# The mixer's coefficient transposes and bias product as units of the expert stream, the bias in fp16

### Which function is being tuned?

```python
def _L1_ffn_ref(x, expert_weights, expert_biases, mixer_w, mixer_b):
    B, S, D_IN, D_OUT, K = (4, 2048, 256, 256, 8)
    logits = jnp.einsum('bsi,ki->bsk', x, mixer_w) + mixer_b
    coeffs = jax.nn.softmax(logits, axis=-1)
    expert_out = jnp.einsum('bsi,koi->bsko', x, expert_weights)
    y = jnp.einsum('bsk,bsko->bso', coeffs, expert_out)
    y = y + jnp.einsum('bsk,ko->bso', coeffs, expert_biases)
    return y
...
x = x + _L1_gnn_ref(adj, _layernorm(x, axis=-1), L1_gnn_W1, L1_gnn_att_src1, L1_gnn_att_dst1, L1_gnn_b1, L1_gnn_W2, L1_gnn_att_src2, L1_gnn_att_dst2, L1_gnn_b2)
x = x + _L1_ffn_ref(_layernorm(x, axis=-1), L1_ffn_expert_weights, L1_ffn_expert_biases, L1_ffn_mixer_w, L1_ffn_mixer_b)
```

### Which lines change?

The transposes of the coefficients of both graphs become one unit (`TURN`) of the expert stream on TensorE, behind unit 2. The bias products become two units, one for each graph, behind unit 5 and unit 13; they take fp16 operands, with the high and low parts of coefficients and biases laid out at partitions 0, 32, 64 and 96, so that one matmul gives all four cross products. Units 0 and 1 wait for the shifted logits in place of the first sum. VectorE makes the parts of the coefficients, and adds a bias unit to `acc` by one operation of 128x512; the first operation of a row tile takes `x2` as its addend. ScalarE copies the turned coefficients behind the exponentials of j = 0. New buffers of setup and counts of waits that follow from the rest are left out below.

```diff
--- before.py
+++ after.py
...
@@ -245,7 +246,9 @@
         mix = pair("mix", [P, NT, EM])
         mixs = pair("mixs", [P, NT])
         coef_low = pair("coef_low", [P, NT, EM])
-        coefT = pair("coefT", [P, NT, P])
+        coefT = sb("coefT", [P, 2, NT, P], F16)
+        coef_full = pair("coef_full", [P, NT, EM])
+        coef_hi = pair("coef_hi", [P, NT, EM], F16)
         acc = pair("acc", [P, NT, D])
 
 
...
@@ -340,9 +343,15 @@
             "z3_ready", "z3_turned", "z3_hi_ready", "z3_lo_ready"))
         logits_made, shifted, mexp_done, coef_ready = (events2(s) for s in (
             "logits_made", "shifted", "mexp_done", "coef_ready"))
-        coef_turned, coefT_ready, mixb_made, acc_ready = (events2(s) for s in (
-            "coef_turned", "coefT_ready", "mixb_made", "acc_ready"))
-        experts_made, experts_used = event("experts_made", 16), event("experts_used", 16)
+        coef_turned, coefT_ready = event("coef_turned"), event("coefT_ready")
+        experts_made, experts_used = event("experts_made", 18), event("experts_used", 18)
+        TURN, BIAS0, BIAS1 = "turn", 16, 17
+        units = [0, 1, 2, TURN, 3, 4, 5, BIAS0, *range(6, 14), BIAS1, 14, 15]
+        summed = [m for m in units if m is not TURN]
+
+        def used_after(m):
+
+            return summed.index(m) + 1
         out_stored = [e.go_on(STEPS) for e in z_stored]
 
         def near(i, g, d):
@@ -421,7 +430,8 @@
                              ):
                 sp.dma_start(dst, src).then_inc(weights2_in, 16)
             sp.wait_ge(zeros_ready, 4)
-            sp.dma_start(eb_sb[0:EM, :], expert_b).then_inc(weights2_in, 16)
+            for a in range(4):
+                sp.dma_start(eb_sb[32 * a:32 * a + EM, :], expert_b).then_inc(weights2_in, 16)
 
 
             sp.wait_ge(s_step, BM_TOP)
...
@@ -732,12 +742,14 @@
                         nc.scalar.activation(mix[g][:, :, :], mix[g][:, :, :], ACT.Exp).then_inc(mexp_done[g].sem, 1)
                 if s is not None:
                     keep_xl(1, 1).then_inc(xl_kept_1[1].sem, 1)
-                if e is not None:
-                    for g in range(2):
-                        act.wait_ge(coef_turned[g].sem, coef_turned[g].now(e))
-                        nc.scalar.copy(coefT[g][:, :, :], bank[g][:, 0:2 * P].rearrange("p (t n) -> p t n", t=NT))\
-                            .then_inc(coefT_ready[g].sem, 1)
+                def keep_coefs():
+                    act.wait_ge(coef_turned.sem, coef_turned.now(e))
+                    nc.scalar.copy(coefT[:, :, :, :],
+                                   bank[units.index(TURN) % 2].rearrange("p (g t n) -> p g t n", g=2, t=NT))\
+                        .then_inc(coefT_ready.sem, 1)
+
                 if s is None:
+                    keep_coefs()
                     return
                 act.wait_ge(cols_kept[0].sem, cols_kept[0].now(s))
                 relu_part(s, 0, 0)
@@ -756,6 +768,8 @@
                         nc.scalar.copy(probsT[(j - 1) % 2][:, 2:4, :, :], turned(1)).then_inc(turn_kept2_a.sem, 1)
                     if j < 4:
                         exps2(s, j % 2, j // 2)
+                    if j == 0 and e is not None:
+                        keep_coefs()
                     if j >= 2:
                         act.wait_ge(h_turned[g].sem, h_turned[g].now(s, k + 1))
                         nc.scalar.activation(hT[g][:, :, k * P:k * P + P],
@@ -965,18 +979,37 @@
             ins.then_inc(s_mm, 1)
 
             pe.wait_ge(weights2_ready, 2)
-            pe.wait_ge(weights2_in, 11 * 16)
+            pe.wait_ge(weights2_in, 14 * 16)
             pe.wait_ge(s_step, BM_NEW)
-            def experts(e, m):
+            def expert_unit(e, at):
+                m, to = units[at], bank[at % 2]
+                if at < 2:
+                    pe.wait_ge(shifted[at].sem, shifted[at].now(e))
+                elif units[at - 2] is TURN:
+                    pe.wait_ge(coefT_ready.sem, coefT_ready.now(e))
+                else:
+                    pe.wait_ge(experts_used.sem, experts_used.now(e, used_after(units[at - 2])))
+                if m is TURN:
+                    for g in range(2):
+                        pe.wait_ge(coef_ready[g].sem, coef_ready[g].now(e))
+                    for g in range(2):
+                        for t in range(NT):
+                            ins = nc.tensor.transpose(to[:, (g * NT + t) * P:(g * NT + t) * P + P], coef[g][:, t, :],
+                                                      ident[:, :])
+                    ins.then_inc(coef_turned.sem, 1)
+                    return
+                if m >= BIAS0:
+                    pe.wait_ge(coefT_ready.sem, coefT_ready.now(e))
+                    for t in range(NT):
+                        ins = nc.tensor.matmul(to[:, t * D:t * D + D], coefT[:, m - BIAS0, t, :], eb_parts[:, :],
+                                               start=True, stop=True)
+                    ins.then_inc(experts_made.sem, 1)
+                    return
                 g, t, two = m // 8, m % 8 // 4, m % 4
-                if m < 2:
-                    pe.wait_ge(acc_ready[m].sem, acc_ready[m].now(e))
-                if m >= 2:
-                    pe.wait_ge(experts_used.sem, experts_used.now(e, m - 1))
                 n = 0
                 for w, zt in ((ew_hi, z3_hi), (ew_hi, z3_lo), (ew_lo, z3_hi)):
                     for c in range(KD):
-                        ins = nc.tensor.matmul(bank[m % 2][:, :], zt[g][:, c, t * P:t * P + P],
+                        ins = nc.tensor.matmul(to, zt[g][:, c, t * P:t * P + P],
                                                w[:, c, two * 2 * D:two * 2 * D + 2 * D], start=(n == 0), stop=(n == 5))
                         n += 1
                 ins.then_inc(experts_made.sem, 1)
@@ -990,10 +1023,12 @@
                 unit = [0]
 
                 def ex(n=1):
-                    for _ in range(n):
-                        if e is not None:
-                            experts(e, unit[0])
-                            unit[0] += 1
+                    if e is None:
+                        return
+                    while n or unit[0] < len(units) and units[unit[0]] in (TURN, BIAS0, BIAS1):
+                        n -= units[unit[0]] not in (TURN, BIAS0, BIAS1)
+                        expert_unit(e, unit[0])
+                        unit[0] += 1
 
                 def source_rows(dst, src):
 
@@ -1064,19 +1099,6 @@
                         ins.then_inc(logits_made[g].sem, 1)
                 if s is not None:
                     w1_product(1, 1)
-                if e is not None:
-                    for g in range(2):
-                        pe.wait_ge(coef_ready[g].sem, coef_ready[g].now(e))
-                        for t in range(NT):
-                            ins = nc.tensor.transpose(bank[g][:, t * P:t * P + P], coef[g][:, t, :], ident[:, :])
-                        ins.then_inc(coef_turned[g].sem, 1)
-                if e is not None:
-                    for g in range(2):
-                        pe.wait_ge(coefT_ready[g].sem, coefT_ready[g].now(e))
-                        for t in range(NT):
-                            ins = nc.tensor.matmul(bank2(g)[:, t, :], coefT[g][:, t, :], eb_sb[:, :],
-                                                   start=True, stop=True)
-                        ins.then_inc(mixb_made[g].sem, 1)
                 if s is None:
                     ex(16)
                     return
...
@@ -1362,6 +1384,11 @@
 
             def mixer_parts():
                 setup(nc.vector.tensor_scalar(b1_b[:, :], b1_b[:, :], 1.0, None, ALU.add))
+                setup(nc.vector.tensor_scalar(eb_parts[:, :], eb_sb[:, :], SPLIT, None, ALU.mult))
+                for at in (32, 96):
+                    setup(nc.vector.scalar_tensor_tensor(out=eb_parts[at:at + 32, :], in0=eb_sb[at:at + 32, :],
+                                                         scalar=SPLIT, in1=eb_parts[at:at + 32, :], op0=ALU.mult,
+                                                         op1=ALU.subtract))
                 for full, hi, lo in ((mw_sb, mw_hi, mw_lo), (watt, watt_hi, watt_lo), (w1_sb, w1_hi, w1_lo)):
                     parts(full, hi, lo)
 
...
@@ -1524,20 +1551,31 @@
                 unit = [0]
 
                 def ex(n=1):
-                    for _ in range(n):
-                        if e is None:
-                            return
-                        m = unit[0]
+                    if e is None:
+                        return
+                    while n or unit[0] < len(summed) and summed[unit[0]] >= BIAS0:
+                        m = summed[unit[0]]
                         unit[0] += 1
+                        if unit[0] > 1:
+                            v.wait_ge(experts_used.sem, experts_used.now(e, unit[0] - 1))
+                        v.wait_ge(experts_made.sem, experts_made.now(e, unit[0]))
+                        made = bank[units.index(m) % 2]
```

(49 more changed lines are left out.)

### What does the profiler show before the change?

One profiled execution on the slowest core, in us unless ns is written; L12 is line 12 of the kernel. 1 busy time (PEld: TensorE's weight loads), 2 busy tenths in 40 slices (PEclk: granted clock), 3 DMA queues, 4 the chain that ended last, 5 costly groups with the idle time before them and its releaser, 6 DMA issues.

```text
span 1920.9 us, 40676 instructions
## 1 busy us (share of the span) xinstructions
PE 1615.0 (84%) x13504; PEld 1189.9 (62%) x13504; DVE 1450.3 (75%) x4436; ACT 1058.2 (55%) x3028; POOL 420.6 (22%) x312
## 2 busy tenths in 40 slices
PE   4999999999999610578899899889889989988997
PEld 3788888888888500366566556656556655665663
DVE  3899989999989588347866866776786686677666
ACT  2787877777878310245545544554554554455450
POOL 1111111111111010421322232232132223123210
PEclk8999999999999655689999999999999999999998
DMA  2212122212121130110110110111011011011000
GB/s 72 66 62 76 60 70 67 73 64 73 63 69 48 51 123 10 66 33 7 39 44 5 44 38 5 44 38 32 17 38 44 5 44 38 11 38 38 22 6 17
DMA packets 85508, 84.56 MB, mean 44 GB/s; under 512 B 6528, under 2 KB 84360, under 8 KB 85208
## 3 DMA queue, kind: packets, MB, share of 16 engines
q1 hardware_dynamic: 85176, 83.22, 13.5%
q0 software_dynamic: 288, 0.79, 0.1%
HBM read 58.26 MB, written 25.72 MB: 44 GB/s over the span
## 4 chain that ended last, share of the span: by engine, by line
PE 41%; DVE 35%; issue 13%; ACT 8%; DVEq 1%; POOL 1%; DMA 1%; POOLq 0%; SPq 0%; ACTq 0%
PE work L812 8%; PE big L979 7%; PE big L812 6%; DVE probs L1507 5%; DVE masked L1248 4%; PE big L842 4%; DVE probsT_lo L1211 3%; PE big L823 3%; DVE acc L1537 3%; DVE hpre L1624 2%; DVE z L1206 2%; DVE stats L1196 2%; PE big L1077 2%; PE turn L855 2%; PE big L806 2%
## 5 line engine op out<-in xcount | busy, mean ns | idle before, releaser
L1537 DVE SCALAR_TENSOR_TENSOR acc<-big,coef_low,acc 128x256 f32<-128x256 f32 x512 | 246.7, 482 | 114.9 <-PE big L979 104.0
L630 ACT ACTIVATE probs<-masked,negmax 128x256 f32<-128x256 f32 x512 | 253.7, 510 | 30.0 <-DVE negmax L1248 30.0
L1248 DVE CUSTOM_DVE_ANT_0 masked<-big,mask_nm 128x256 f32<-128x256 f32 x512 | 186.3, 420 | 31.7 <-issue 11.6
L812 PE MATMUL work<-xl,probsT 128*128 128x128 f32 (+1 forms) x1280 | 192.1, 305 | 2.4 <-ACT probsT L756 1.5
L812 PEld LDWEIGHTS work<-xl,probsT 128*128 128x128 f32 x1280 | 175.5, 198 | 17.7 <-ACT probsT L756 4.1
L588 POOL TENSOR_TENSOR wide_masked<-wide,mask_ds 128x1024 f32<-128x1024 f32 x64 | 149.8, 2352 | 160.7 <-DVE negmax L1507 129.4
L611 ACT ACTIVATE probs<-probs,negmax 128x256 f32<-128x256 f32 x320 | 158.9, 499 | 36.7 <-DVE negmax L1507 36.2
L1211 DVE SCALAR_TENSOR_TENSOR probsT_lo<-turn,probsT_hi 128x512 f16<-128x512 f32 x256 | 164.4, 684 | 16.6 <-ACT probsT_hi L620 16.1
L1507 DVE CUSTOM_DVE_ANT_0 probs<-wide_masked,relu 128x256 f32<-128x256 f32 x320 | 140.2, 488 | 40.1 <-ACT relu L686 35.4
L979 PE MATMUL big<-ew_hi,z_hi 128*128 128x512 f16 x512 | 152.8, 380 | 15.7 <-DVE acc L1537 13.8
L506 POOL TENSOR_TENSOR rstd<-var,minus_half 128x2 f32<-128x2 f32 x64 | 45.1, 704 | 541.6 <-DVE var L1202 541.5
(11 more groups left out here) (246 smaller groups left out, 3660.2 us busy)
## 6 DMA issues: line engine op xcount, KB each, us to landing
x_in<-in_x_dram SPq DMA_DIRECT2D x32, 256.0 KB, 2.7
adj_in<-in_adj_dram SPq DMA_DIRECT2D x32, 256.0 KB, 2.9
x_keep<-in_x_dram SPq DMA_DIRECT2D x32, 256.0 KB, 2.7
x_dram<-x SPq DMA_DIRECT2D x32, 256.0 KB, 2.2
z_dram<-z SPq DMA_DIRECT2D x32, 256.0 KB, 2.2
z<-z_dram SPq DMA_DIRECT2D x32, 256.0 KB, 4.2
adj_in<-in_adj_t_dram SPq DMA_DIRECT2D x32, 256.0 KB, 4.3
x_keep<-x_dram SPq DMA_DIRECT2D x32, 256.0 KB, 2.9
```

Source lines behind the costliest of these rows:

```text
L630: ins = nc.scalar.activation(probs[u % 2][:, k, :], masked[u % 2][:, k, :], ACT.Exp, bias=negmax[g][:, u, k:k + 1], scale=-1.0, accum_out= ...
L812: ins = nc.tensor.matmul(dst, lhs(c), rhs(c), start=(c == 0), stop=(c == chunks - 1))
L1248: ins = nc.vector.tensor_tensor_reduce(masked[u % 2][:, k, :], big4(0 if u == 0 else 1)[:, k, :], mask_nm[g][:, k % 2, :], -1.0, -2 * MASK ...
L1537: ins = nc.vector.scalar_tensor_tensor(out=acc[g][:, t, :], in0=bank[m % 2][:, b * D:b * D + D], scalar=coef_low[g][:, t, 2 * two + b:2 * ...
```

### How long did it take before?

| | before |
|---|---|
| time, median of 3 runs | 1920.87 us (1918.32 to 1924.47) |
| the profiled execution, its own time | 1922.66 us |
| its span | 1920.9 us |
| TensorE (PE) busy | 1615.0 us (84%) |
| TensorE weight loads (PEld) busy | 1189.9 us (62%) |
| VectorE (DVE) busy | 1450.3 us (75%) |
| ScalarE (ACT) busy | 1058.2 us (55%) |
| GpSimd (POOL) busy | 420.6 us (22%) |
| fp32 bias product, 128 records (L1077) | 45.1 us |
| expert products, 3 x 512 (L979) | 457.4 us |
| expert sums, 512 (L1537) | 246.7 us |

### Did it help?

Slower: a run takes 0.7% more time than it did.

| | before | after |
|---|---|---|
| time, median | 1920.17 us (5 runs, 1915.45 to 1924.47) | 1934.27 us (5 runs, 1929.78 to 1935.21) |
| ratio, 95% interval | | 1.007 (1.0049 to 1.0091) |
| span of the profiled execution | 1920.9 us | 1933.4 us |
| TensorE busy | 1615.0 us | 1597.2 us |
| VectorE busy | 1450.3 us | 1461.5 us |

A forecast was written before the change was run, and what follows sets the result against it. A chain of small waits, not TensorE, was taken to hold the step. Head gain and bank wait about cancel; bias units +18 us over 15 steps, clock -10 and +13, end -3: +18 us, 1939 us, range 1916 to 1957.

The forecast's parts named there:

- TensorE's saved work is worth nothing by itself: Second loop: fp16 bias saves about 1.5 us of TensorE, but a chain of small waits holds the step there.
- The head of the step gets shorter: Up to the first row maxima: about 1.2 us earlier; the clock's fall during the bias gone, worth about 10 us.
- The first bias unit costs 0.6 us a step: Later expert stream: its addition of 0.69 us comes before the next graph's activations, on the path: 0.6 us.
- The second costs 0.6 us a step: Later expert stream: the second bias unit makes unit 14 wait for the sum of unit 13: 0.6 us.
- The turn's place in the two banks costs 1.3 us a step: Expert stream: unit 3 must wait until VectorE has added up unit 2; one unit more behind that wait, 1.3 us.
- the new gap another 13 us in all through the clock: TensorE idle about 4.5 us between units 1 and 2; a clock fall there hits unit 2 and the turn: +13 us.
- The last step gives back 3 us: End of the run, where the bias takes 3.74 us before the last 16 units: gives back 3 us.

### Why was the prediction right, and where three of its terms were not?

The kernel takes 14.1 us more (1934.27 against 1920.17 us), 1939 us had been forecast. The main cause is that the two units with the expert biases stand in the stream of expert products, at places where the rest of the step waits for them: with both left out and all else kept, the changed kernel took 1913.50 us, 20.8 us less and less than the kernel before. What the shorter head of the step (the part up to the first row maxima) gained was meanwhile mostly lost to the half clock of TensorE and to the place of the coefficients' transposes (the turn) in the two banks.

Steps in which the clock stayed up show the balance. They are 67.44 us long before the change. With the bias units left out, the clock held by unused matmuls and the turn in a bank of its own they are 66.41 us, so the new order without the bias gains 1.03 us. The bias units add 1.41 us to that (67.82 us), and the turn's place in the banks another 0.65 us (68.47 us). The clock takes about as much from either kernel: holding it made a step of the changed one 0.76 us shorter, and the mean step before the change is 0.78 us above 67.44 us. The head's losses can be removed in place of the bias units as well: with the clock held and the turn in its own bank, bias units included, the kernel took 1909.48 us.

- **TensorE's saved work is worth nothing by itself**: right. Its busy time fell by 18 us, and its waits for VectorE's sums ahead of the expert products rose from 14 to 74 us over the run.
- **The head of the step gets shorter**: right. 1.2 us a step had been forecast, and some 10 us in all for the steps in which the clock fell during the fp32 bias product; together that is 1.9 us a step. The first row maxima start 1.9 us earlier on average, and 1.1 us earlier than in those steps of the kernel before in which the clock stayed up.
- **The first bias unit costs 0.6 us a step, by VectorE's addition of 0.69 us ahead of the activations of the second graph**: right in the mean. Between the activations of the two graphs the changed kernel loses 0.64 us. It is 0.82 us against the steps in which the kernel before had no fall of the clock there (7.08 against 6.26 us). With the addition cut to 8 columns (in the kernel with the gap filled and the turn in its own bank) 0.52 us of it came back, and 1909.48 us became 1902.22 us; with the unit left out, all of it. What makes up the other 0.3 us was not separated.
- **The second costs 0.6 us a step, since unit 14 then waits for the sum of unit 13**: right, 0.59 us. It stayed when the additions were cut, and was gone when the units were left out; unit 14 then started 0.50 us after the transposes ahead of it, in place of 1.04 us.
- **The turn's place in the two banks costs 1.3 us a step, and the new gap another 13 us in all through the clock**: both are real, but both were mis-sized, and this step failed in adding them up. They hide each other. With 17 unused matmuls in the gap the clock stayed up and the kernel took 1922.13 us, 12.1 us less. Only then did the banks matter: with the turn in a bank of its own as well, 1909.48 us, another 12.7 us, or 0.70 us a step in place of 1.3. With that bank but the gap left idle it was 1932.66 us, nothing beyond noise. So the clock alone costs 1.44 us a step, 22 us in all in place of 13, and the banks add next to nothing to it. Of the lead of 1.9 us a step 1.5 us were lost by the start of the activations, where I had reckoned 2.2 us (1.3 us and 13 us over 15 steps).
- **The last step gives back 3 us**: wrong, it took 0.8 us more. The term left out the bias units there. Without them this step took 27.7 us, 2.5 us less than before the change (30.2 us); with them 31.0 us. The turn and the two bias units each put a wait of 0.7 to 0.95 us in a stream that has nothing else to do.

So 1939 us came within 5 us partly by luck: the losses at the head were reckoned some 10 us too high and the last step 4 us too low. The mechanism of the two bias units, the larger part of the loss at full clock, was right. The step was also taken as 66 us long; it is 68.2 us on average, which enters no term.

The clock isn't what sets the two kernels apart. It also fell in the kernel before, in nine of its 15 steps: six of them without a fall are 67.4 us long, and seven with a fall 68.9 to 69.5 us. Against those of 67.4 us the changed kernel with its clock held still has 68.47 us in its undisturbed steps, 1.03 us more; with it free the two means, 69.11 and 68.22 us, differ by 0.9 us. The kernel before with its clock held was not run. The Trainium skill describes this fall (TensorE: Matmul & The Clock Gate, under "HAM oscillation — how this bites in real kernels"): a wait in every turn of a loop lets the clock fall there every time. The traces of the changed kernel agree: a wait of 4.4 us in 14 of the 15 steps and of 3.5 us in the last of them, and PEclk 0.50 within it or right behind it in all 15.

### What carries over to other kernels?

Before a small product is moved into a stream of units that alternate between two buffers, ask which unit then waits for its neighbour in place of the one before that, and what stands behind its addition on the other engine. Here two units, each of 0.39 us of matmuls and 0.69 us of addition, cost 1.05 us a step at the places where they were put, and 1.4 us in steps at full clock. And work that fills one hole can open a longer one behind it: follow the engine to its next wait, and look at the granted clock there, before the filled hole is booked as gain. Two losses that lie in the same stretch of the same engine must not simply be added: here they were worth 1.44 and 0.70 us a step one at a time, and 1.46 us together.

### What did the runs show of the hardware?

- In the kernel before the clock fell in nine of the 15 steps although TensorE's longest wait for the coefficients was 2.4 us (2.0 us in most steps): eight times at the head of a step, and three times some 20 us later, behind a wait of 1.7 to 1.8 us. With a wait of 4.4 us (3.5 us in the last) it fell in all 15.
- Seventeen matmuls of 512 columns that compute nothing of use took 3.83 us a step of idle time and made the changed kernel 12.1 us faster, by the clock alone: PEclk is 1.00 from 1000 to 1880 us. It did not hold everywhere: with the same matmuls, the turn in its own bank and no bias units the clock fell in five of 15 steps, behind a wait of 1.67 us later in the step.
- In the changed kernel an operation of VectorE on 16 elements a partition (L1611) took 1.95 us, and in the same step 0.17 us for the other graph. It ended at 1351.47, and GpSimd's two masks of the step, 4.66 us from 1346.78, ended at 1351.44. The Trainium skill (SBUF — State Buffer, "SBUF: two separate sides") has VectorE's operations with two SBUF inputs and GpSimd's share one pair of ports as an exclusive lock, which fits. In the kernel before the same operation takes 1.94 us (1345.06 to 1347.00), so it explains no part of the difference.
